# Attention block kernel: the value product of a head pair placed directly behind the scores of the next pair, the denominators one pair later

## The chip, the cores and the metric

The kernel runs on one core of one Trainium2 chip. The metric is the device time of one execution in microseconds (us), median of several runs. Engines are called TensorE (PE in the profile; PEld is its weight load), VectorE (DVE), ScalarE (ACT), GpSimd (POOL) and SyncE (SP, which only issues DMAs here).

## What is computed

Tokens x are 32 sequences of 256 rows with 128 features, 16 heads of 64. All is float32 in the reference.

```python
x = layernorm(tokens)
h = rmsnorm(x) * norm_w
q, k, v = h @ Wq, split(h @ Wkv)              # 16 heads of 64
q, k = q/|q| * (q_gamma+1)*8, k/|k| * (k_gamma+1)*8
sim = tanh(q @ k.T / 50) * 50 * 64**-0.5
out = softmax(sim) @ v
x1 = tokens + out @ Wo
y = gelu(layernorm(x1) @ sign(w1).T*alpha1 + b1) @ sign(w2).T*alpha2 + b2
result = x1 + y
```

## The kernel before, in words

The tokens are worked off in 16 groups of 512 (two sequences). One iteration of the main loop attends group g and, in the gaps between the attention products, prepares group g + 1 (projections) and finishes group g - 1 (output projection and feed-forward). Iteration 0 has nothing to finish and iteration 15 nothing to prepare; `first()` (lines 712 to 722) prepares group 0 and `last()` (743 to 757) finishes group 15.

An iteration has eight slots, one for each pair j of heads, and a slot has six places. `SLOTS` (lines 43 to 52) is written out by hand: it says which job stands at which place of which slot. A job is a piece of TensorE work that fills one of three PSUM banks of `work`; the bank is the place modulo 3 (`iteration_jobs`, line 90), so places 0 and 3 share a bank, 1 and 4, 2 and 5. Before TensorE starts a job it waits until the job before it in that bank has been copied out (`pe.wait_ge(work_taken[this.bank], this.turn)`, line 620). The jobs are:

- `qk` t: a 128-row tile of the queries (even t) or keys (odd t), three half-precision matmuls of 512 columns (line 632). ScalarE empties it: a square into `squares` (line 523) and then a copy into `raw` (line 546 for even t, line 544 for odd t), and the copy frees the bank.
- `v` t: a tile of the values, three such matmuls (line 637), copied by ScalarE (line 536).
- `ss` i: sums over squares (line 643). It waits for the squares of its four `qk` tiles (line 641). VectorE empties it.
- `pv` i: the value product of head pair i (line 652), 16 instructions; VectorE copies it into `o_sb` (line 895).
- `x`, `ta`, `t2`, `ty`: transposes; `wo`: output projection (line 613), which waits for the four `divide` steps of VectorE (line 875); `h`: feed-forward, emptied by ScalarE's Gelu (line 552); `y`: second layer (line 677).

Behind place 0 of slot j TensorE does the scores of pair j (line 695, 16 instructions on 64-row halves of the array) into a PSUM tile of their own. Before place 5 it does the denominators of pair j - 1 (line 708, eight instructions on 32-column quarters), from the key sums that GpSimd makes of the exponentials (line 477). In slot 0 these are those of pair 7 of the group before. VectorE then takes the reciprocal of all eight pairs' denominators, and SP sends it out to DRAM and back, spread over partitions (`dens`), for the four `divide` steps.

ScalarE works the same slot in its own order, written at lines 583 to 592; `takes` empties those jobs at the named places of `SLOTS` that are ScalarE's (`qk`, `v`, `h`), whatever they are:

```python
for j in range(PAIRS):
    gelus_first = j == PAIRS - 1
    takes(j, [0, 1] if gelus_first else [0])
    tanh(j, 0)
    takes(j, [] if gelus_first else [1])
    tanh(j, 1)
    takes(j, [2])
    exp(j, 0)
    exp(j, 1)
    takes(j, [3, 4, 5])
```

VectorE goes through the places as well (lines 953 to 985): at each it empties the job there if it is VectorE's, then does what stands at that place besides (`unit_vectors(j + 1)` at place 0, the work of `VECTOR_WORK`).

Of the kernel before, what the change touches and what calls it, by code (L numbers as in the profile page):

```python
# [10 lines left out]
GROUPS = BATCH * SEQ // TOK  # L11
NTT = TOK // P
PAIRS = HEADS // 2
# [24 lines left out]
PREP, FIN, NORM = "prep", "fin", "norm"  # L38
BANKS = 3
PLACES = 6  # L40
SCORES_AFTER, DENOMINATORS_BEFORE = 0, 5

SLOTS = [
    [(PREP, "x", 0), (PREP, "qk", 0), (PREP, "qk", 1), (FIN, "pv", 7), (PREP, "v", 0), (PREP, "v", 1)],
    [(PREP, "qk", 2), (PREP, "qk", 3), (PREP, "qk", 12), (NORM, "pv", 0), (PREP, "v", 2), (PREP, "ss", 0)],
    [(PREP, "qk", 13), (PREP, "qk", 14), (PREP, "qk", 15), (NORM, "pv", 1), (PREP, "v", 3), (PREP, "ss", 3)],
    [(PREP, "qk", 4), (PREP, "qk", 5), (FIN, "wo", 0), (NORM, "pv", 2), (PREP, "v", 4), None],
    [(FIN, "ta", 0), (PREP, "qk", 6), (PREP, "qk", 7), (NORM, "pv", 3), (PREP, "qk", 8), (PREP, "qk", 9)],
    [(PREP, "ss", 1), (PREP, "qk", 10), (PREP, "qk", 11), (NORM, "pv", 4), (PREP, "ss", 2), (FIN, "t2", 0)],
    [(PREP, "v", 5), (PREP, "v", 6), (NORM, "pv", 5), (FIN, "h", 0), (FIN, "h", 1), (FIN, "h", 2)],  # L50
    [None, (FIN, "h", 3), (PREP, "v", 7), (NORM, "pv", 6), (FIN, "y", 0), (FIN, "ty", 0)],
]
# [31 lines left out]
def slot_jobs(slot, prep, fin):  # L84

    keep = {NORM: True, PREP: prep, FIN: fin}
    return [[job] if job is not None and keep[job[0]] else [] for job in SLOTS[slot]]
# [52 lines left out]
def job_of(g, kind, i, prep=True, fin=True):  # L140

    if isinstance(g, int) and g == 0:
        return Job(AT_0.jobs[kind, i])
    return Job((AT_1 if prep else AT_1_ENDING).jobs[kind, i], g - 1)


def last_job(kind, i):
    return Job(AT_LAST.jobs[kind, i])
# [33 lines left out]
def build(nc, x, wq, wkv, wo, w1, w2, vectors, sel32, out):  # L182
# [8 lines left out]
    with ExitStack() as ctx:  # L191
# [410 lines left out]
        def _(pe):  # L602
# [9 lines left out]
            def wo_step(j, parity, bank):  # L612
                return nc.tensor.matmul(bank, wo_sb[:, j, :], o_sb[:, o_place(j, parity), :], start=(j == 0),  # L613
                                        stop=(j == PAIRS - 1))
# [69 lines left out]
            def scores(g, j, s, kt):  # L684
                if s == 0 and kt == 0:

                    pe.wait_ge(units_ready, g * PAIRS + (j + 1))
                if kt == 0 and not (isinstance(g, int) and g == 0 and j == 0):

                    pe.wait_ge(scores_taken, g * (2 * PAIRS) + (2 * j + s - 1))  # L690
                for e in range(2):
                    own = slice(e * DH, (e + 1) * DH)
                    c = (e * KT + kt) * SEQ
                    keys = units[j % 2][own, 1, s * SEQ + kt * P:s * SEQ + (kt + 1) * P]
                    mm = nc.tensor.matmul(score[:, s, c:c + SEQ], keys, units[j % 2][own, 0, s * SEQ:(s + 1) * SEQ],  # L695
                                          start=True, stop=True)
                if kt == KT - 1:
                    mm.then_inc(scores_full, 1)

            def denominators(g, j):  # L700
                if j == 0 and not (isinstance(g, int) and g == 0):
                    pe.wait_ge(rden_ready, g)

                pe.wait_ge(sums_ready, g * (2 * PAIRS) + (2 * j + 2))
                for s in range(2):
                    for e in range(2):
                        q = 32 * (2 * e + s)
                        mm = nc.tensor.matmul(den_ps[q:q + 32, 0:SEQ], den_sel[:, j, :], key_sums[j % 2][:, s, e, :],  # L708
                                              start=(j == 0), stop=(j == PAIRS - 1))
                mm.then_inc(den_done, 1)  # L710
# [13 lines left out]
            def iteration(g, b, prep, fin):  # L724
                def find(kind, i):
                    return job_of(g, kind, i, prep, fin)

                for j in range(PAIRS):
                    for place, part in enumerate(slot_jobs(j, prep, fin)):
                        if place == DENOMINATORS_BEFORE:  # L730
                            if j:
                                denominators(g, j - 1)
                            elif not (isinstance(g, int) and g == 0):
                                denominators(g - 1, PAIRS - 1)
                        for kind_of, kind, i in part:
                            group = {NORM: g, PREP: g + 1, FIN: g - 1}[kind_of]
                            job(find(kind, i), find, kind, i, group, b if kind_of == NORM else 1 - b)
                        if place == SCORES_AFTER:
                            for s in range(2):
                                for kt in range(KT):  # L740
                                    scores(g, j, s, kt)

            def last():
                alone = score[:, 0, 0:TOK]
                for kind, i in LAST:
                    if kind == "wo":

                        pe.wait_ge(scores_taken, GROUPS * 2 * PAIRS)
                        for j in range(PAIRS):
                            if j % 2 == 0:  # L750
                                pe.wait_ge(o_divided, (GROUPS - 1) * 4 + (j // 2 + 1))
                            step = wo_step(j, 1, alone)
                        step.then_inc(work_full, 1)
                        continue
                    job(last_job(kind, i), last_job, kind, i, GROUPS - 1, 1)
                    if kind == "pv":
                        denominators(GROUPS - 1, PAIRS - 1)

            run(pe, first, iteration, last)


# [292 lines left out]
```

## Time and profile before

| | us |
|---|---|
| median of 3 runs | 1284.28 (1274.25 to 1284.98) |
| the profiled execution | 1273.51 |
| its span, first to last instruction | 1271.7 |
| TensorE busy | 1162.2 (91%) |
| ScalarE busy | 918.8 (72%) |
| VectorE busy | 704.3 (55%) |
| GpSimd busy | 478.1 (38%) |
| mean granted TensorE clock | 0.977 of full speed |

Every view below is of the one profiled execution. In a timeline row the first number is the start in us from the beginning of the span, the second the length in us of the piece, then the engine, the line of the kernel, the operation, what it writes and reads with shapes, and how many instructions are merged in the row. A bracket at the end gives the time for which the engine stood idle just before, and which instruction released it. Matmuls are pipelined, so the length of a row overlaps the next row; the step from one row's start to the next one's is what a piece costs TensorE.

### The profile page before, as it was taken

The page shows a single profiled execution, that of the slowest core. Times are in us where ns is not written, and L with a number is a line of the kernel's source. Part 1 is how long each engine was busy: PE and PEld are TensorE (multiplying, and loading weights), DVE is VectorE, ACT ScalarE, POOL GpSimd, SP SyncE. Part 2 cuts the span into 40 slices and gives each one's busy share as a digit, 9 for nine tenths or more (in the row PEclk, how much of TensorE's full clock was granted, in tenths as well). Part 3 has the DMA queues.
Part 4 walks back from the last instruction along what each step waited for, and adds up shares of the span by engine and source line. Part 5 has one row for each costly group of instructions (what it writes and reads, how often), then busy time and mean ns, then how long its engine had stood idle before and what let it go on. Part 6 is the DMA issues. An engine that isn't in the chain of part 4 may idle for free.

```text
span 1271.7 us, 20253 instructions
## 1 busy us (share of the span) xinstructions
PE 1162.2 (91%) x7560; PEld 566.3 (45%) x7560; DVE 704.3 (55%) x937; ACT 918.8 (72%) x1251; POOL 478.1 (38%) x551
## 2 busy tenths in 40 slices
PE   5897989999999999999999999999999999997765
PEld 1344444444444444444444444444444444444332
DVE  5654555665556566555656555565654656554532
ACT  6796677876867787686788867678777778875340
POOL 0343524344352533435253352534325343333410
PEclk9998999999999999999999999999999999998888
DMA  3325335171533507143350713426062342606221
GB/s 108 110 50 133 76 95 140 38 179 35 137 81 96 138 31 186 34 124 94 89 144 26 182 44 101 117 66 167 18 166 67 101 116 65 159 19 158 68 58 35
DMA packets 78447, 122.44 MB, mean 96 GB/s; under 512 B 7952, under 2 KB 34576, under 8 KB 78352
## 3 DMA queue, kind: packets, MB, share of 16 engines
q1 hardware_dynamic: 77536, 120.36, 36.7%
q8 instruction: 62, 1.02, 0.3%
q10 hardware_dynamic: 816, 0.80, 0.2%
q14 instruction: 33, 0.27, 0.1%
HBM read 111.95 MB, written 9.18 MB: 95 GB/s over the span
## 4 chain that ended last, share of the span: by engine, by line
PE 61%; DVE 14%; DMA 10%; ACT 10%; issue 4%; SPq 1%; POOL 1%; DVEq 0%; ACTq 0%; POOLq 0%
PE score L695 13%; PE work L652 11%; PE work L632 9%; PE work L613 9%; DMA dens<-den_rows 6%; PE work L637 5%; DVE o_sb L875 4%; PE work L677 4%; PE work L643 4%; DVE units L867 3%; PE den_ps L708 3%; ACT probs L575 2%; ACT hid L552 2%; ACT probs L580 2%; DMA norms<-norm_rows 1%
## 5 line engine op out<-in xcount | busy, mean ns | idle before, releaser
L477 POOL TENSOR_TENSOR key_sums<-probs 128x512 f32<-128x512 f32 x256 | 355.8, 1412 | 603.3 <-ACT probs L580 602.2
L575 ACT ACTIVATE probs<-score 128x1024 f32<-128x1024 f32 x256 | 262.4, 1033 | 142.4 <-PE score L695 142.2
L695 PE MATMUL score<-units 64*128 64x256 f32 x2048 | 266.7, 402 | 33.9 <-DVE units L867 33.9
L580 ACT ACTIVATE probs<-probs 128x1024 f32<-128x1024 f32 x256 | 258.8, 1075 | 0.2
L652 PE MATMUL work<-probs,v_sb 128*64 128x256 f32 x2048 | 249.6, 386 | 0.0
L695 PEld LDWEIGHTS score<-units 64*128 64x128 f32 x2048 | 194.3, 193 | 107.0 <-issue 49.5
L895 DVE COPY o_sb<-work 128x512 f32<-128x512 f32 x128 | 88.4, 690 | 232.8 <-PE work L652 232.7
L867 DVE TENSOR_TENSOR units<-raw,norms 128x1024 f32<-128x1024 f32 x128 | 186.9, 1460 | 18.6 <-DMA norms<-norm_rows 18.6
L523 ACT ACTIVATE squares<-work 128x512 f32<-128x512 f32 x256 | 156.4, 611 | 50.1 <-PE work L632 49.3
L652 PEld LDWEIGHTS work<-probs,v_sb 128*64 128x64 f32 x2048 | 135.8, 137 | 114.4 <-issue 59.0
L536 ACT ACTIVATE v_sb<-work 128x512 f32<-128x512 f32 x128 | 76.6, 616 | 109.4 <-PE work L637 109.2
L613 PE MATMUL work<-o_sb,wo_sb 128*128 128x512 f32 x240 | 108.4, 605 | 11.5 <-DVE o_sb L875 11.5
L875 DVE TENSOR_TENSOR o_sb<-o_sb,dens 128x1024 f32<-128x1024 f32 x64 | 88.5, 1383 | 43.9 <-DMA dens<-den_rows 41.4
L632 PE MATMUL work<-xT_hi,w_hi 128*128 128x512 f16 x256 | 99.8, 390 | 1.9 <-DVE xT_lo L887 1.7
L632 PE MATMUL work<-xT_lo,w_hi 128*128 128x512 f16 x256 | 97.9, 382 | 0.0
L632 PE MATMUL work<-xT_hi,w_lo 128*128 128x512 f16 x256 | 97.8, 382 | 0.0
L448 POOL TENSOR_TENSOR mom<-stat 128x4 f32<-128x4 f32 x32 | 32.9, 1029 | 157.1 <-DVE stat L918 128.2
L546 ACT ACTIVATE raw<-work,small 128x512 f32<-128x512 f32 x128 | 89.6, 700 | 0.0
L708 PE MATMUL den_ps<-key_sums,consts 128*32 128x256 f32 x1024 | 81.8, 390 | 1.0 <-POOL key_sums L477 1.0
L544 ACT ACTIVATE raw<-work 128x512 f32<-128x512 f32 x128 | 78.8, 616 | 0.0
L613 PEld LDWEIGHTS work<-o_sb,wo_sb 128*128 128x128 f32 x240 | 45.0, 193 | 70.1 <-issue 70.1
L643 PE MATMUL work<-squares,consts 128*32 128x512 f32 x512 | 67.5, 598 | 6.4 <-ACT squares L523 6.4
(89 smaller groups left out, 1076.9 us busy)
## 6 DMA issues: line engine op xcount, KB each, us to landing
norms<-norm_rows SPq DMA_DIRECT2D x256, 256.0 KB, 4.9
dens<-den_rows SPq DMA_DIRECT2D x128, 256.0 KB, 4.4
norm_rows<-rnorm SPq DMA_DIRECT2D x17, 256.0 KB, 2.0
x_in<-in_tokens_dram SPq DMA_DIRECT2D x16, 256.0 KB, 3.7
residual<-in_tokens_dram SPq DMA_DIRECT2D x16, 256.0 KB, 2.8
out_dram<-out_sb SPq DMA_DIRECT2D x16, 256.0 KB, 2.3
probs<-in_Wkv_dram SPq DMA_DIRECT2D x2, 512.0 KB, 7.1
den_rows<-rden SPq DMA_DIRECT2D x64, 8.0 KB
```

The source lines that it names most:

```text
L477: nc.gpsimd.tensor_tensor(key_sums[b][:, s, :, :], tiles[:, :, 0, :], tiles[:, :, 1, :], ALU.add)\
L523: return nc.scalar.activation(squares[:, n % SQUARES, :], work[:, job.bank, :], ACT.Square)
L575: nc.scalar.activation(probs[j % 2][s][:, :], score[:, s, :], ACT.Tanh, scale=1.0 / SOFTCLAMP).then_inc(scores_taken, 1)
L580: nc.scalar.activation(probs[j % 2][s][:, :], probs[j % 2][s][:, :], ACT.Exp, scale=SOFTCLAMP * DH ** -0.5).then_inc(probs_ready, 1)
L613: return nc.tensor.matmul(bank, wo_sb[:, j, :], o_sb[:, o_place(j, parity), :], start=(j == 0), stop=(j == PAIRS - 1))
L632: mm = nc.tensor.matmul(bank, w[:, col:col + P], xt[:, :], start=(s == 0), stop=(s == 2))
L643: mm = nc.tensor.matmul(bank[32 * c:32 * c + 32, :], sum_sel[:, i, :], squares[:, rank(4 * i + c, group) % SQUARES, :], start=True, stop=True)
L652: mm = nc.tensor.matmul(bank[e * DH:(e + 1) * DH, s * SEQ:(s + 1) * SEQ], v_sb[parity][:, s * KT + kt, (2 * i + e) * DH:(2 * i + e + 1) * DH],
L695: mm = nc.tensor.matmul(score[:, s, c:c + SEQ], keys, units[j % 2][own, 0, s * SEQ:(s + 1) * SEQ], start=True, stop=True)
L708: mm = nc.tensor.matmul(den_ps[q:q + 32, 0:SEQ], den_sel[:, j, :], key_sums[j % 2][:, s, e, :], start=(j == 0), stop=(j == PAIRS - 1))
L867: nc.vector.tensor_tensor(units[j % 2][:, :, :], raw[:, t:t + 2, :], norms[j % 2][:, :, :], ALU.mult)\
L875: nc.vector.tensor_tensor(o, o, dens[k % 2][:, :, :, :], ALU.mult).then_inc(o_divided, 1)
```

## The change

`pv` moves in slots 0 to 5 to the place directly behind the scores: to place 1 in slots 0, 1, 2, 4 and 5 (in slot 3 it stays behind `wo`, in slots 6 and 7 where it was). The jobs that stood at places 1 and 2 of those slots move to places 2 and 3. The denominators of pair i - 1 now stand directly behind the value product of pair i, so one slot later than before; those of pair 7 stay before place 5 of slot 0. `last()` does the denominators of pairs 6 and 7 behind the value product of pair 7. The loops of ScalarE, VectorE and GpSimd are not edited; they follow `SLOTS`.

```diff
-SCORES_AFTER, DENOMINATORS_BEFORE = 0, 5
+SCORES_AFTER, LAST_DENOMINATORS_BEFORE = 0, 5
 
 SLOTS = [
-    [(PREP, "x", 0), (PREP, "qk", 0), (PREP, "qk", 1), (FIN, "pv", 7), (PREP, "v", 0), (PREP, "v", 1)],
-    [(PREP, "qk", 2), (PREP, "qk", 3), (PREP, "qk", 12), (NORM, "pv", 0), (PREP, "v", 2), (PREP, "ss", 0)],
-    [(PREP, "qk", 13), (PREP, "qk", 14), (PREP, "qk", 15), (NORM, "pv", 1), (PREP, "v", 3), (PREP, "ss", 3)],
+    [(PREP, "x", 0), (FIN, "pv", 7), (PREP, "qk", 0), (PREP, "qk", 1), (PREP, "v", 0), (PREP, "v", 1)],
+    [(PREP, "qk", 2), (NORM, "pv", 0), (PREP, "qk", 3), (PREP, "qk", 12), (PREP, "v", 2), (PREP, "ss", 0)],
+    [(PREP, "qk", 13), (NORM, "pv", 1), (PREP, "qk", 14), (PREP, "qk", 15), (PREP, "v", 3), (PREP, "ss", 3)],
     [(PREP, "qk", 4), (PREP, "qk", 5), (FIN, "wo", 0), (NORM, "pv", 2), (PREP, "v", 4), None],
-    [(FIN, "ta", 0), (PREP, "qk", 6), (PREP, "qk", 7), (NORM, "pv", 3), (PREP, "qk", 8), (PREP, "qk", 9)],
-    [(PREP, "ss", 1), (PREP, "qk", 10), (PREP, "qk", 11), (NORM, "pv", 4), (PREP, "ss", 2), (FIN, "t2", 0)],
+    [(FIN, "ta", 0), (NORM, "pv", 3), (PREP, "qk", 6), (PREP, "qk", 7), (PREP, "qk", 8), (PREP, "qk", 9)],
+    [(PREP, "ss", 1), (NORM, "pv", 4), (PREP, "qk", 10), (PREP, "qk", 11), (PREP, "ss", 2), (FIN, "t2", 0)],
     [(PREP, "v", 5), (PREP, "v", 6), (NORM, "pv", 5), (FIN, "h", 0), (FIN, "h", 1), (FIN, "h", 2)],
     [None, (FIN, "h", 3), (PREP, "v", 7), (NORM, "pv", 6), (FIN, "y", 0), (FIN, "ty", 0)],
 ]
...
                     for place, part in enumerate(slot_jobs(j, prep, fin)):
-                        if place == DENOMINATORS_BEFORE:
-                            if j:
-                                denominators(g, j - 1)
-                            elif not (isinstance(g, int) and g == 0):
-                                denominators(g - 1, PAIRS - 1)
+                        if (j, place) == (0, LAST_DENOMINATORS_BEFORE) and not (isinstance(g, int) and g == 0):
+                            denominators(g - 1, PAIRS - 1)
                         for kind_of, kind, i in part:
                             group = {NORM: g, PREP: g + 1, FIN: g - 1}[kind_of]
                             job(find(kind, i), find, kind, i, group, b if kind_of == NORM else 1 - b)
+                            if kind == "pv" and i:
+                                denominators(group, i - 1)
...
                     if kind == "pv":
+                        denominators(GROUPS - 1, PAIRS - 2)
                         denominators(GROUPS - 1, PAIRS - 1)
```

## Rows read from the trace of the kernel before

**Rows 1.** Busy time, one group: stretch, length, PE, PEld, DVE, ACT, POOL, clock, DMA.

```profile
333.00:407.10 74.10, 71.21 (x472) 34.69 (x472) 42.81 (x58) 57.20 (x78) 30.17 (x34) 1.00 0.40 101
```

**Rows 2.** Timeline of TensorE, slot 0 of one iteration.

```profile
407.11 2.00 PE L695 MATMUL score<-units 64*128 64x256 f32 x16 [1.48 <-DVE units L867]
409.04 0.39 PE L632 MATMUL work<-xT_hi,w_hi 128*128 128x512 f16 x1
...
410.44 1.95 PE L652 MATMUL work<-probs,v_sb 128*64 128x256 f32 x16
412.32 0.39 PE L637 MATMUL work<-w_hi,xT_hi 128*128 128x512 f16 x1
...
413.07 0.64 PE L708 MATMUL den_ps<-key_sums,consts 128*32 128x256 f32 x8
413.64 0.39 PE L637 MATMUL work<-w_hi,xT_hi 128*128 128x512 f16 x1
...
415.04 2.00 PE L695 MATMUL score<-units 64*128 64x256 f32 x16
```

**Rows 3.** Timeline of ScalarE in the same slot.

```profile
408.29 1.02 ACT L575 ACTIVATE probs<-score 128x1024 f32<-128x1024 f32 x1 [4.67 <-PE score L695]
...
409.90 0.60 ACT L523 ACTIVATE squares<-work 128x512 f32<-128x512 f32 x1 [0.58 <-PE work L632]
...
410.39 0.68 ACT L546 ACTIVATE raw<-work,small 128x512 f32<-128x512 f32 x1
...
410.96 1.03 ACT L575 ACTIVATE probs<-score 128x1024 f32<-128x1024 f32 x1
411.87 0.61 ACT L523 ACTIVATE squares<-work 128x512 f32<-128x512 f32 x1
...
412.35 0.62 ACT L544 ACTIVATE raw<-work 128x512 f32<-128x512 f32 x1
...
412.82 2.03 ACT L580 ACTIVATE probs<-probs 128x1024 f32<-128x1024 f32 x2
...
414.72 1.11 ACT L536 ACTIVATE v_sb<-work 128x512 f32<-128x512 f32 x2
```

**Rows 4.** Timeline of TensorE: the scores of slots 4, 5, 6, then 2, 3.

```profile
371.12 2.00 PE L695 MATMUL score<-units 64*128 64x256 f32 x16
...
379.40 2.00 PE L695 MATMUL score<-units 64*128 64x256 f32 x16
...
387.57 2.00 PE L695 MATMUL score<-units 64*128 64x256 f32 x16
...
423.18 2.00 PE L695 MATMUL score<-units 64*128 64x256 f32 x16
...
431.32 2.00 PE L695 MATMUL score<-units 64*128 64x256 f32 x16
```

**Rows 5.** Timeline in iteration 0: a job held by a bank not yet copied.

```profile
47.09 0.68 ACT L546 ACTIVATE raw<-work,small 128x512 f32<-128x512 f32 x1
...
47.83 0.39 PE L637 MATMUL work<-w_hi,xT_hi 128*128 128x512 f16 x1 [0.62 <-ACT raw L546]
```

**Rows 6.** Timeline of TensorE at the end of slot 5: sums of squares, transposes.

```profile
384.91 1.07 PE L643 MATMUL work<-squares,consts 128*32 128x512 f32 x8 [0.23 <-ACT squares L523]
...
386.34 0.65 PE L667 MATMUL work<-consts,residual 128*128 128x128 f32 x4
```

**Rows 7.** Timeline of TensorE in iteration 15: scores with the value product behind them.

```profile
1161.74 2.00 PE L695 MATMUL score<-units 64*128 64x256 f32 x16
1163.67 1.95 PE L652 MATMUL work<-probs,v_sb 128*64 128x256 f32 x16
```

**Rows 8.** Timeline of TensorE, end of slot 7: the transposes behind the second layer.

```profile
404.57 0.63 PE L681 MATMUL work<-consts,turning 128*128 128x128 f32 x4 [0.43 <-DVE turning L903]
```

**Rows 9.** Waits: engine, line, releaser: us in total, times, longest.

```profile
PE work L613 <- DVE o_sb L875: 11.5, 14, 4.7
```

**Rows 10.** Timeline of TensorE: slot 0 of a group with a slow start.

```profile
630.63 3.65 PE L695 MATMUL score<-units 64*128 64x256 f32 x16 [1.48 <-DVE units L867]
```

## The prediction, made before the changed kernel was timed

> **What bounds the kernel now.** I read the busy time by stretches first. A settled group takes 74.1 us, of which TensorE is busy 71.2 and ScalarE 57.2 [rows 1]. So TensorE sets the time and ScalarE has 17 us of slack per group, but only as an average over the group. The timelines of both engines in one slot show why that slack is usable today. In slot 0 the scores take 407.11 to 409.04 = 1.93, two `qk` jobs 1.40, the value product 1.88, one `v` job 0.75, the denominators 0.57, two `v` jobs 1.40: scores to scores 7.93 with no wait [rows 2]. ScalarE in the same slot does tanh, square and copy of the first `qk`, second tanh, square and copy of the second `qk`, both exponentials, then the `v` copies [rows 3]. Both `qk` jobs are thus emptied before the exponentials, while TensorE is in the value product. A small piece of the trace shows the price where no other work is between: in iteration 0 a job stood 0.62 for its bank, and began 0.06 after ScalarE's copy ended (47.09 + 0.68 to 47.83) [rows 5].
>
> **What the diff does to that order.** Moving `pv` to place 1 pushes two ScalarE jobs from places 1 and 2 to places 2 and 3. ScalarE's loop is not edited: it empties place 1 between the two tanh, place 2 behind the second tanh, and places 3 to 5 behind both exponentials. So after the change one `qk` is emptied before the exponentials and the other behind them, and nothing is left for ScalarE while TensorE does the value product. Place 3 has the bank of place 0 of the next slot, so TensorE, which runs in order, is held there with the next scores queued behind.
>
> **The chain, step by step.** All times from the start of a slot's scores. The two tanh are done at 1.18 (408.29 - 407.11) + 2 x 0.91 (410.96 to 411.87) = 3.00. TensorE does scores 1.93, value product 1.88, denominators 0.57, and starts the first `qk` at 4.38. ScalarE's square of it starts 0.86 later (409.04 to 409.90); then copy after 0.49, next after 0.57, exponentials 1.90 (412.82 to 414.72), second square 0.48, second copy 0.62, and 0.06 to TensorE [rows 2, 3, 5]. That is 4.98: the bank of place 3 is free at 9.36. With an odd tile first the steps are 0.86 + 0.48 + 0.47 + 1.90 + 0.49 + 0.68 + 0.06 = 4.94. A job that needs only the second square can start after 0.86 + 0.49 + 0.57 + 1.90 + 0.61 + 0.06 = 4.49. One more `qk` or `v` costs 0.65, plus 0.10 where a tiled block follows (0.75 for one, 1.40 for two) [rows 2].
>
> - Slot 0: TensorE could begin the next slot's `qk` at 4.38 + 3 x 0.65 + 0.10 + 0.57 + 0.65 = 7.65; the bank is free at 9.36. Next scores at 10.11, against 7.93: +2.18.
> - Slot 1 has no denominators, so the first `qk` starts at 3.81 and the bank is free at 8.75; scores at 9.50, against 8.14 (415.04 to 423.18) [rows 2, 4]: +1.36.
> - Slot 2: `ss` 3 at place 5 needs the square of the `qk` of place 3: 4.38 + 4.49 = 8.87 (TensorE is there at 6.43). The sums take 0.96: from 384.91 to the transposes at 386.34 is 1.43, which holds denominators of 0.57, and leaving the tiled block costs 0.10 more [rows 2, 6]. Then a `qk`, 0.75: 10.58, against 8.14: +2.44.
> - Slot 4: `ss` 1 at place 0 of slot 5 waits for the bank, 9.36 + 0.96 = 10.32, against 8.28 (371.12 to 379.40) [rows 4]: +2.04.
> - Slot 5: `ss` 2 now directly follows its last `qk` and waits until 8.87; TensorE is there at 5.78, a wait of 3.1 where it was 0.23 [rows 6]. With 0.96 and the 1.23 from the transposes to the scores (386.34 to 387.57): 11.06, against 8.17: +2.89.
> - Slot 6: one entry into a tiled block less, 0.10, but slot 7's first `h` waits for a Gelu timed from ScalarE, so nothing.
> - Slot 7: the denominators lay in the shade of VectorE's step between `y` and `ty`, where TensorE was still idle 0.43 [rows 8]. Ahead of `y` they cost their 0.57.
> - Slot 3 gains: `wo` waited 11.5 us in 14 groups for the divided outputs, 0.82 each [rows 9]. Slots 0 to 2 are now 6 us longer, and the reciprocal starts at nearly the same distance into slot 0, so that wait goes; one entry less, 0.10. Together -0.92.
>
> Sum: 2.18 + 1.36 + 2.44 + 2.04 + 2.89 + 0.57 - 0.92 = +10.6 per group, and 14 full groups give +148. Iteration 0 has slots 1, 2, 4 and 5 alike (8.7), and slot 0 without a value product, where I take 0.6: +9.3. The end has the denominators of pairs 6 and 7 behind the last value product and slot 7 as above: +1.5. Nothing is added on VectorE, GpSimd or SP. VectorE copies the value product earlier, at about 4.7, before its bank is wanted at 5.7. GpSimd's key sums of pair j need the denominators of pair j - 2, done early in slot j, before the exponentials of pair j.
>
> The clock is the unknown term. In the shown group the scores behind the 1.48 wait of slot 0 took 2.00; in another, same wait, 3.65, at 1.2 GHz instead of 2.4 [rows 2, 10], and three groups of the 14 went like that: 1.65 each. Every group now gets waits of 3.1, 2.4, 2.1, 1.9 and 1.7, and the thin stretch ahead of slot 0 is longer by the 0.57 that denominators filled. Bounds: no fall at all (the three go too, -5), or falls at four places in each of 14 groups (4 x 14 x 1.65 - 5 = +87). I take nine more falls than now, nearer the lower end, as most of the old 1.48 waits caused none: +15. Sum against the profiled execution: 1273.5 + 148 + 9.3 + 1.5 + 15 = 1447. That execution is 10.8 below the median of the three runs, near the fastest; I add nothing for that.
>
> **A rule weighed against this.** Two `qk` jobs between scores and value product cost 1.40 and not 1.30, one 0.75 and not 0.65: 0.10 for entering a tiled block [rows 2]. Scores with the value product behind them take 1.93, as with a `qk` behind them [rows 2, 7], so the leaving is paid in any case and only entries are saved. The Trainium skill (TensorEngine Tiling (Array Packing), section Key Properties) says that changing the tiling mode drains the engine; by that rule alone the change is a gain, as it packs the tiled blocks together. The trace agrees on the direction, at 0.10 a change. That is the rival below.
>
> **Rivals.**
> Not slower: ScalarE's copies stay hidden and only TensorE's own order counts. Entries into tiled blocks from half-precision jobs fall from 19 to 12 per group (-0.70); three places where denominators and sums of squares were neighbours in one mode part (+0.33, at 0.11 each: the 0.10 again and rounding); slot 7 +0.57; `wo` -0.82: -0.6 per group, some -9: 1264. For it: ScalarE's 17 us of slack [rows 1]. Against it: ScalarE's order, in which the exponentials stand ahead of place 3. It decides if the bank of place 3 is free within 3.3 of the first `qk`'s start, not 4.98. Chance 0.04.
> The clock falls wherever TensorE waits over 2 us, and at slot 0: 1432 + 87 = 1519. For it: the slow start shown came behind a shorter wait [rows 10]. Against it: most of those waits left the clock alone, and the new ones have dense work ahead of them. Chance 0.09.
> Half the price: ScalarE enters a slot with nothing left to do and makes up in it what the slot before lost, so that waits come in every second slot: 1273.5 + 79 = 1353. Against it: its first new work in each slot still waits for the scores (1.18) and then for the `qk` behind the denominators. Chance 0.07.
>
> **How the numbers follow.** The forecast (a wait of 1.7 to 3.1 in five slots of each group, 1447) has 0.80. The range reaches down to 1416, where all terms are a tenth smaller and the clock never falls, and up to 1490, half of the way between the forecast and every place falling. No change that can be told (within 1%, about what a measurement of this kernel can tell from none) 0.03, faster by over 1% 0.01, slower 0.96.
>
> **What would show it.** In the profile after: TensorE waits with ScalarE's `raw` copies as releaser, about 5.8 per group at the places 0 of slots 1, 2 and 5, and with `squares` as releaser about 5.5 per group in slots 2 and 5; scores to scores of 10.1, 9.5, 10.6, 10.3 and 11.1 in slots 0, 1, 2, 4, 5; ScalarE's wait for the first `qk` of about 2.2 in each of these; the wait of `wo` near zero; TensorE's busy time nearly the same and its share under 82%. The forecast is wrong if those places show no wait, or if the slots are longer by other releasers (VectorE's units, GpSimd's key sums, the `dens` DMA).

## The result, and the profile after

The changed kernel takes 1495.17 us (median of 4 runs, 1489.36 to 1506.81) against 1279.26 for the kernel before. The ratio is 1.170, 95% interval 1.160 to 1.180: slower, as forecast, but by more than the range allowed (1416 to 1490). The profiled execution took 1493.88 with a span of 1492.1, 220.4 more than before.

First the page of the kernel after, its line of busy times:

```profile
PE 1222.6 (82%) x7560; PEld 593.2 (40%) x7560; DVE 701.7 (47%) x937; ACT 924.3 (62%) x1251; POOL 481.3 (32%) x551
```

TensorE is busy 60 us longer with the same 7560 instructions (1162.2 before). Waits alone can't do that: some matmuls ran slower. The mean granted clock is 0.935 of full speed, 0.977 before.

The waits of the kernel after (who waited for whom: us in total, times, longest):

```profile
PE work L643 <- ACT squares L523: 85.3, 33, 3.1
...
PE work L643 <- ACT raw L544: 30.6, 15, 2.0
PE work L632 <- ACT raw L546: 27.6, 15, 1.8
PE work L632 <- ACT raw L544: 23.3, 15, 2.0
...
PE work L681 <- DVE turning L903: 15.9, 16, 1.0
...
PE work L613 <- DVE o_sb L875: 4.5, 1, 4.5
```

The first four rows are the waits that were forecast: TensorE stands for ScalarE's squares (slots 2 and 5) and for its copies out of the bank of place 3 (at place 0 of slots 1, 2 and 5; in slot 5 the job that waits there is sums of squares), 167 us in all. The wait of `wo` is gone but for the last iteration [rows 9], and the transposes behind `y` wait 1.0 where it was 0.43 [rows 8].

Slot 2 of one iteration of the kernel after, timeline of TensorE and ScalarE:

```profile
319.56 2.00 PE L695 MATMUL score<-units 64*128 64x256 f32 x16
...
321.48 1.95 PE L652 MATMUL work<-probs,v_sb 128*64 128x256 f32 x16
323.36 0.64 PE L708 MATMUL den_ps<-key_sums,consts 128*32 128x256 f32 x8
...
323.93 0.39 PE L632 MATMUL work<-xT_hi,w_hi 128*128 128x512 f16 x1
...
324.79 0.60 ACT L523 ACTIVATE squares<-work 128x512 f32<-128x512 f32 x1 [2.12 <-PE work L632]
...
325.86 2.00 ACT L580 ACTIVATE probs<-probs 128x1024 f32<-128x1024 f32 x2
...
327.75 0.60 ACT L523 ACTIVATE squares<-work 128x512 f32<-128x512 f32 x1
...
328.49 1.94 PE L643 MATMUL work<-squares,consts 128*32 128x512 f32 x8 [2.44 <-ACT squares L523]
...
330.36 0.61 PE L632 MATMUL work<-xT_hi,w_hi 128*128 128x512 f16 x1
...
331.75 2.07 PE L695 MATMUL score<-units 64*128 64x256 f32 x16
```

This is to be read against [rows 2, 3]. ScalarE stands 2.12 for the first `qk`, squares and copies it, does both exponentials, and only then the second square. TensorE waits 2.44 for it; the forecast had 2.44 (8.87 less 6.43). But then the sums of squares take 1.94 and a half-precision matmul 0.61, where a `qk` matmul took 0.39 [rows 2] and the sums 1.07 [rows 6]. The stretches around that wait say why (stretch, length, busy time of PE, PEld, DVE, ACT, POOL with instructions, granted clock, DMA share, GB/s):

```profile
326.00:328.40 2.40, 0.05 (x1) 0.00 (x0) 1.21 (x2) 2.40 (x4) 1.35 (x2) 1.00 0.71 202
328.40:330.40 2.00, 1.91 (x9) 0.28 (x10) 0.00 (x0) 0.92 (x2) 1.84 (x6) 0.53 0.96 223
```

TensorE stood still in the first of them at full clock and got 0.53 in the next, so nearly all of it at 1.2 GHz. Such a drop of the granted clock is called a fall below. It does not always come there: in one iteration in which the clock fell a wait earlier, the scores of slot 2 are slow and the sums behind the same 2.44 are not.

```profile
229.33 0.45 PE L632 MATMUL work<-xT_hi,w_hi 128*128 128x512 f16 x1 [1.84 <-ACT raw L546]
...
230.57 3.15 PE L695 MATMUL score<-units 64*128 64x256 f32 x16
...
240.65 1.06 PE L643 MATMUL work<-squares,consts 128*32 128x512 f32 x8 [2.44 <-ACT squares L523]
```

Two groups, from the scores of one slot 0 to those of the next:

```profile
208.90:300.00 91.10, 77.16 (x474) 37.83 (x474) 42.95 (x58) 57.60 (x78) 30.66 (x34) 0.93 0.32 82
...
750.40:837.00 86.60, 72.69 (x472) 35.08 (x472) 42.74 (x58) 57.46 (x78) 30.46 (x34) 0.98 0.34 86
```

A group took 74.1 with 71.2 busy at clock 1.00 [rows 1]. Now one takes 86.6 to 91.3, and those at the lower clock are the longer ones; the same work makes TensorE busy 72.7 in one and 77.2 in the other.

### The profile page after: what moved, and what is told of

Same layout as the page of the kernel before. It is cut to its first block, busy times and chain, and to the rows that moved or that the text cites. A ratio compares the mean times of both kernels' runs of the same rounds, so it can differ in the third digit from the quotient of the medians.

```text
span 1492.1 us, 20253 instructions
## 1 busy us (share of the span) xinstructions
PE 1222.6 (82%) x7560; PEld 593.2 (40%) x7560; DVE 701.7 (47%) x937; ACT 924.3 (62%) x1251; POOL 481.3 (32%) x551
## 4 chain that ended last, share of the span: by engine, by line
PE 64%; ACT 19%; issue 8%; DVE 5%; DMA 3%; POOL 0%; SPq 0%; DVEq 0%; POOLq 0%
PE score L695 16%; PE work L652 14%; PE work L632 8%; ACT probs L580 8%; PE work L613 7%; PE work L643 4%; PE work L677 4%; PE den_ps L708 4%; PE work L637 3%; ACT squares L523 3%; ACT raw L546 3%; ACT hid L552 2%; ACT raw L544 2%; DVE units L867 1%; ACT L552 1%
## 5 line engine op out<-in xcount | busy, mean ns | idle before, releaser
L477 POOL TENSOR_TENSOR key_sums<-probs 128x512 f32<-128x512 f32 x256 | 360.3, 1428 | 890.5 <-ACT probs L580 714.5
L575 ACT ACTIVATE probs<-score 128x1024 f32<-128x1024 f32 x256 | 253.3, 1022 | 166.1 <-PE score L695 165.7
L695 PE MATMUL score<-units 64*128 64x256 f32 x2048 | 292.0, 431 | 32.4 <-DVE units L867 32.4
L695 PEld LDWEIGHTS score<-units 64*128 64x128 f32 x2048 | 211.1, 211 | 119.8 <-issue 52.0
L867 DVE TENSOR_TENSOR units<-raw,norms 128x1024 f32<-128x1024 f32 x128 | 175.2, 1370 | 13.5 <-DMA norms<-norm_rows 13.5
L643 PE MATMUL work<-squares,consts 128*32 128x512 f32 x512 | 82.4, 717 | 116.0 <-ACT squares L523 85.3
L893 DVE SCALAR_TENSOR_TENSOR sumsq<-work,sumsq 128x512 f32<-128x512 f32 x48 | 33.2, 691 | 203.3 <-PE work L643 203.3
L632 PE MATMUL work<-xT_hi,w_lo 128*128 128x512 f16 x256 | 101.7, 397 | 0.0
L875 DVE TENSOR_TENSOR o_sb<-o_sb,dens 128x1024 f32<-128x1024 f32 x64 | 83.4, 1304 | 20.6 <-DMA dens<-den_rows 20.5
L632 PEld LDWEIGHTS work<-xT_hi,w_hi 128*128 128x128 f16 x256 | 24.9, 97 | 153.0 <-issue 53.3
```

Source lines behind the costliest of these rows:

```text
L477: nc.gpsimd.tensor_tensor(key_sums[b][:, s, :, :], tiles[:, :, 0, :], tiles[:, :, 1, :], ALU.add)\
L575: nc.scalar.activation(probs[j % 2][s][:, :], score[:, s, :], ACT.Tanh, scale=1.0 / SOFTCLAMP).then_inc(scores_taken, 1)
L632: mm = nc.tensor.matmul(bank, w[:, col:col + P], xt[:, :], start=(s == 0), stop=(s == 2))
L643: mm = nc.tensor.matmul(bank[32 * c:32 * c + 32, :], sum_sel[:, i, :], squares[:, rank(4 * i + c, group) % SQUARES, :], start=True, stop=True)
L867: nc.vector.tensor_tensor(units[j % 2][:, :, :], raw[:, t:t + 2, :], norms[j % 2][:, :, :], ALU.mult)\
```

## Experiments

### ScalarE's exponentials ahead of both copies

```diff
-                    takes(j, [2])
+                    exps_first = j in (0, 1, 2, 4, 5)
+                    takes(j, [] if exps_first else [2])
                     exp(j, 0)
                     exp(j, 1)
-                    takes(j, [3, 4, 5])
+                    takes(j, [2, 3, 4, 5] if exps_first else [3, 4, 5])
```

> The changed kernel with one edit on ScalarE alone: in slots 0, 1, 2, 4 and 5 both exponentials are done ahead of the jobs of places 2 and 3, in the time in which ScalarE stood idle for the first qk. Theory (the place of the value product costs nothing itself; the loss is ScalarE's order, exponentials between the copies of place 2 and place 3, and the clock falls that its waits bring): the chain from the first qk to the second copy shrinks from 4.98 to about 3.1, TensorE's waits for ScalarE fall from about 10.9 us a group to about 2.5, falls of the clock become rare, time about 1300 (1285 to 1320). Rival (the packing of the tiled blocks or the later denominators cost something of their own): stays above 1430.

Measured: 1319.11, ratio 1.032 (1.030 to 1.034). So 176 of the 216 us went with an edit of ScalarE's order alone, TensorE's order left as changed. Slot 2 of this run, ScalarE and the sums of squares:

```profile
363.87 2.00 ACT L580 ACTIVATE probs<-probs 128x1024 f32<-128x1024 f32 x2
...
366.10 0.60 ACT L523 ACTIVATE squares<-work 128x512 f32<-128x512 f32 x1 [0.23 <-PE work L633]
366.59 0.68 ACT L546 ACTIVATE raw<-work,small 128x512 f32<-128x512 f32 x1
367.16 0.60 ACT L523 ACTIVATE squares<-work 128x512 f32<-128x512 f32 x1
...
367.91 1.06 PE L644 MATMUL work<-squares,consts 128*32 128x512 f32 x8 [0.55 <-ACT squares L523]
```

The exponentials now fill the 2.1 in which ScalarE stood, only one copy stands between the two squares, and the wait is 0.55 in place of 2.44. The packing of the tiled blocks (the jobs that use halves or quarters of the array: scores, value products, denominators, sums of squares) and the later denominators are both still in this run, and 40 of the 216 us are left, so they are not what costs most. The time is 19 above the 1300 expected. A group without a fall takes 76.6, which is 2.5 over 74.1 or 35 us in 14 groups; 1.1 of the 2.5 is in slot 5 (9.27, before 8.17), where the sums still wait up to 1.2 for a square. And the falls did not become rare: in 7 of the 13 iterations from 2 to 14 the scores of slot 0 started at 1.2 GHz, where it was 3 in the kernel before. Two groups of this run, the first with such a start:

```profile
264.80:343.10 78.30, 72.64 (x472) 35.86 (x472) 44.66 (x58) 57.51 (x78) 29.31 (x34) 0.98 0.37 95
888.10:964.70 76.60, 71.26 (x472) 34.85 (x472) 44.86 (x58) 57.41 (x78) 30.37 (x34) 1.00 0.38 97
```

### The two halves of the change

The denominators alone: the loop of the changed kernel with the old `SLOTS`.

```diff
 SLOTS = [
-    [(PREP, "x", 0), (FIN, "pv", 7), (PREP, "qk", 0), (PREP, "qk", 1), (PREP, "v", 0), (PREP, "v", 1)],
+    [(PREP, "x", 0), (PREP, "qk", 0), (PREP, "qk", 1), (FIN, "pv", 7), (PREP, "v", 0), (PREP, "v", 1)],
...
```

> The kernel before with the second half of the change alone: the denominators of pair i - 1 behind the value product of pair i, jobs at their old places. Theory: three joins with the sums of squares lost (+0.33), three entries saved (-0.30), 0.23 of the wait for squares covered, 0.57 in slot 7 out of the shade of VectorE: +0.4 us a group, time about 1279, within 1% of before. Rival (the later denominators hold up GpSimd's key sums or VectorE's reciprocal, and with them the group): slower by over 3%, above 1310.

Measured: 1282.59, ratio 1.003 (1.001 to 1.005). No hold-up of GpSimd or VectorE. What the move costs most is seen at the end of slot 7:

```profile
250.65 3.70 PE L677 MATMUL work<-hid,sgn2T 128*128 128x512 f32 x8
255.35 0.63 PE L681 MATMUL work<-consts,turning 128*128 128x128 f32 x4 [1.00 <-DVE turning L903]
```

In the kernel before, the denominators stood in that step, and 0.43 was still idle behind them [rows 8]:

```profile
399.87 3.70 PE L677 MATMUL work<-hid,sgn2T 128*128 128x512 f32 x8
403.50 0.64 PE L708 MATMUL den_ps<-key_sums,consts 128*32 128x256 f32 x8
```

The step from `y` to the transposes is 4.70 either way (399.87 to 404.57 before). Ahead of `y` their 0.57 is paid. The other slots make up for part of it: from slot 0 to slot 0 without slot 3, whose length varies, the sum is 60.63 against 60.21, the +0.4 a group that was expected.

The places alone: the old loop with the new `SLOTS`.

```diff
 SLOTS = [
-    [(PREP, "x", 0), (PREP, "qk", 0), (PREP, "qk", 1), (FIN, "pv", 7), (PREP, "v", 0), (PREP, "v", 1)],
+    [(PREP, "x", 0), (FIN, "pv", 7), (PREP, "qk", 0), (PREP, "qk", 1), (PREP, "v", 0), (PREP, "v", 1)],
...
```

> The kernel before with the first half of the change alone: value product at place 1, denominators of pair j - 1 still before place 5. Theory: all the five waits stand; the first qk starts 0.57 earlier in slots 0, 2 and 4 as no denominators are ahead of it, slot 7 keeps its shade, together about 2.4 us a group less than the changed kernel: about 1460, falls of the clock about as many. Rival (the denominators behind the value product are what costs): near 1280.

Measured: 1441.11, ratio 1.127 (1.124 to 1.129). Three quarters of the loss, 162 of 216 us, is in the places alone. The denominators alone cost 4; the other 50 come only with both, as the denominators behind the value product start the first `qk` 0.57 later and so lengthen its waits, and as more falls come. The time is 19 lower than expected. Its waits:

```profile
PE work L643 <- ACT squares L523: 76.8, 33, 3.1
...
PE work L681 <- DVE turning L903: 7.4, 16, 1.0
```

The slots came out as reckoned (9.51, 9.51, 10.11 and 9.76 for slots 0, 1, 2 and 4 from the starts of the scores), so what was off is "as many" falls: slot 2, whose wait is now shorter by 0.57, had its 10.11 in most groups and no fall. From iteration 1 to 14 the clock fell in slot 5 in all 14, in or just behind slot 2's sums in 4, and at the start of slot 0 in 6 of the 13 from 2 on: 24 places, where the kernel after has 33 by the same count.

### TensorE kept busy in its waits

```diff
+            FILL = {("ss", 3): 19, ("ss", 2): 25, ("qk", 13): 15, ("ss", 1): 17, ("ty", 0): 8}
+            def keep_busy(count, reciprocals, alone=False):
+                if count and reciprocals:
+                    pe.wait_ge(rden_ready, reciprocals)
+                for _ in range(count):
+                    nc.tensor.matmul(den_ps[:, SEQ:2 * SEQ], w_hi[:, 0:P], sgn1T[:, 0:SEQ], start=alone, stop=alone)
...
+                            if not (isinstance(g, int) and g == 0):
+                                keep_busy(FILL.get((kind, i), 0), g if kind_of == PREP else g - 1, (kind, i) == ("qk", 13))
                             job(find(kind, i), find, kind, i, group, b if kind_of == NORM else 1 - b)
...
                         if place == SCORES_AFTER:
+                            if j == 0 and not (isinstance(g, int) and g == 0):
+                                keep_busy(12, g - 1)
```

> The changed kernel with idle matmuls (half precision, 256 columns, into an unused half of the denominators' bank) filled into TensorE's waits: 15, 19, 17 and 25 ahead of the waiting jobs of slot 2 place 0, slot 2 place 5, slot 5 place 0 and slot 5 place 4, 8 ahead of the transposes of slot 7, 12 ahead of the scores of slot 0. Each fill is shorter than the wait that it stands in, so the waits keep their length. Theory (39 falls of the clock in 14 groups, where 12 were reckoned with, make up the 48 us by which the prediction missed): the clock stays at 2.4 GHz in the groups, mean above 0.97, time about 1437 (1430 to 1450). Rival (the miss is in the length of the waits, and the clock costs little): 1480 or above.

Measured: 1432.09, ratio 1.120 (1.118 to 1.122). More work on TensorE made the kernel 63 us faster. Slot 2 and a whole group of this run:

```profile
317.57 2.24 PE L706 MATMUL den_ps<-sgn1T,w_hi 128*128 128x256 f16 x19
...
320.18 1.07 PE L643 MATMUL work<-squares,consts 128*32 128x512 f32 x8 [0.36 <-ACT squares L523]
321.18 0.39 PE L632 MATMUL work<-xT_hi,w_hi 128*128 128x512 f16 x1
```

```profile
291.60:376.70 85.10, 81.71 (x568) 44.15 (x568) 42.82 (x58) 57.37 (x78) 30.26 (x34) 1.00 0.33 88
```

One wait was left open: 1.5 at place 0 of slot 1, for a `raw` copy.

```profile
PE work L632 <- ACT raw L544: 23.3, 15, 2.0
```

The sums start as late after their `qk` as before, since ScalarE decides, but take 1.07 and not 1.94. All groups but the first of the 14 take 85.1 (85.05 to 85.07), at clock 1.00.

A smaller fill, shown against the one above, leaves the three shorter waits and the start of slot 0 open as well:

```diff
-            FILL = {("ss", 3): 19, ("ss", 2): 25, ("qk", 13): 15, ("ss", 1): 17, ("ty", 0): 8}
+            FILL = {("ss", 3): 19, ("ss", 2): 25}
...
-                            if j == 0 and not (isinstance(g, int) and g == 0):
-                                keep_busy(12, g - 1)
```

> The changed kernel with idle matmuls in the two longest waits alone (19 in slot 2 and 25 in slot 5, ahead of the sums of squares). Theory (a fall comes from the stretch that TensorE stands still, longest waits first; falls at slot 0's scores, about 8 in 14 groups, and behind the 2.0 wait of slot 5, 3 in 14, are their own): slot 2 at 10.7 and the end of slot 5 as with all waits filled, slot 0 still long in half of the groups, time about 1449 (1440 to 1458). Rival (the falls pull one another along, and the rest go with the longest ones): about 1433. Other rival (the falls move to the unfilled waits): above 1465.

Measured: 1452.72, ratio 1.137 (1.131 to 1.143), the time that the theory gave, but not with its falls. Two of its groups:

```profile
470.60:555.70 85.10, 75.92 (x516) 39.17 (x516) 43.95 (x58) 57.37 (x78) 29.24 (x34) 1.00 0.34 88
727.40:815.70 88.30, 79.19 (x516) 40.99 (x516) 42.84 (x58) 57.60 (x78) 30.36 (x34) 0.96 0.33 84
```

Seven of the 14 groups have no fall with those waits open (85.06 to 85.31); six take 86.6 to 88.4, and the first 91.2. Slot 0 started slow in 4 of 13 iterations, not in half; in 4 of 14 the scores of slot 2 did, behind the open 1.84, and in 4 the first sums of slot 5 were slow, behind the open 2.04. These 12 places, and a longer slow start of iteration 1, cost 21.2 us over the run with the larger fill. So the shorter waits let the clock fall in some groups and not in others. Slot 0 had 8 such starts in the kernel after, so some went with the filled waits, as the first rival had it.

### A version that beats both

Since places cost and the packing gives 0.10 an entry, the denominators were packed only where that saves something, with every job at its old place:

```diff
...
-                        if place == DENOMINATORS_BEFORE:
+                        if place == DENOMINATORS_BEFORE and (j in (1, 2, 6, 7) or not find_pv(j, prep, fin)):
                             if j:
                                 denominators(g, j - 1)
...
                             job(find(kind, i), find, kind, i, group, b if kind_of == NORM else 1 - b)
+                            if kind == "pv" and j in (0, 3, 4, 5):
+                                denominators(group, i)
```

(`find_pv` asks whether the slot has a value product at all.)

> The kernel before, jobs at their old places, with the denominators of the same pair directly behind the value product in slots 0, 3, 4 and 5 only, where that saves an entry into a tiled block (0.10 each in slots 0, 3 and 4) or covers the wait for squares (0.30 in slot 5, as measured with the denominators moved alone); in slots 1 and 2 they keep their neighbour in the same tiling mode, in slots 6 and 7 their old place. Theory (an entry is worth 0.10, ScalarE's order untouched): -0.6 us a group, -8 in all, ratio 0.993. Rival (entries are hidden by something else): ratio 1.000.

Measured: 1266.65, ratio 0.991 (0.987 to 0.994). The end of slot 3:

```profile
440.18 1.95 PE L652 MATMUL work<-probs,v_sb 128*64 128x256 f32 x16
442.06 0.64 PE L708 MATMUL den_ps<-key_sums,consts 128*32 128x256 f32 x8
442.63 0.39 PE L637 MATMUL work<-w_hi,xT_hi 128*128 128x512 f16 x1
```

Value product 1.88, denominators 0.57, as in [rows 2], and the `v` job that stood between them enters no tiled block any more. Slots 0 and 4 are 0.11 shorter than before (7.82 and 8.17), which is the entry; slot 5 is 0.30 shorter (7.87), which is the covered wait for the squares. So the entries are about half of what the version gains in a group.

The same version with idle matmuls ahead of the scores of slot 0:

```diff
...
                         if place == SCORES_AFTER:
+                            if j == 0 and not (isinstance(g, int) and g == 0):
+                                keep_busy(12)
```

> The kernel of the run e5 with 12 idle matmuls ahead of the scores of slot 0 in each iteration but the first, in the 1.48 wait for VectorE's units. Theory (three or more falls of the clock a run at that place, 1.65 each, are avoided): 5 to 8 us less than e5, ratio 0.988, groups of the same length to 0.1 us. Rival (the clock falls there for another reason, or the idle matmuls run past the wait): as e5 or slower.

Measured: 1260.91, ratio 0.986 (0.983 to 0.989), the fastest of all. The fill and the scores behind it:

```profile
401.29 1.47 PE L702 MATMUL den_ps<-sgn1T,w_hi 128*128 128x256 f16 x12
402.93 2.00 PE L695 MATMUL score<-units 64*128 64x256 f32 x16 [0.17 <-DVE units L878]
```

From iteration 2 to 14 the scores wait 0.17 in place of 1.48 and take 2.00, never 3.65 as in [rows 10]. Its six runs lie within 2.6 us (1259.37 to 1261.93); the seven without the fill spread over 13.5. The groups were not as even as expected: from iteration 2 to 14 they run from 73.2 to 74.6, as slot 3 still waits now and then for the divided outputs.

The same fill on the kernel before, with no other edit:

> The kernel before with the 12 idle matmuls ahead of the scores of slot 0 alone. Theory: the three falls go, 5 to 8 us, ratio 0.995, and its runs lie closer together than those of the kernel before. Rival: ratio 1.000.

Measured: 1272.44, ratio 0.995 (0.993 to 0.997), with no fall at slot 0 from iteration 2 to 14. Its twelve runs lie within 6.2 us, the eighteen of the kernel before within 16.5.

## Why the prediction was right in direction and wrong in size

The waits held: ScalarE's order puts the exponentials between the copies of places 2 and 3, and TensorE waits. The slots, from the starts of the scores, without falls of the clock (the run with the larger fill):

| slot | before | forecast | measured |
|---|---|---|---|
| 0 | 7.93 | 10.11 | 10.08 |
| 1 | 8.14 | 9.50 | 9.51 |
| 2 | 8.14 | 10.58 | 10.69 |
| 4 | 8.28 | 10.32 | 10.33 |
| 5 | 8.17 | 11.06 | 11.16 |
| 6 and 7 | 19.54 | 20.11 | 20.11 |

Term by term, between the scores of slot 0 in iterations 1 and 15 (14 groups): before 1048.2, after 1251.8, with the larger fill 1192.3.

- Waits and order: forecast +148. Measured 1192.3 - 1048.2 = 144.1, and 5 more for the three falls that the 1048.2 holds: +149. Slot 3 gained what was said, the wait of `wo`.
- **The clock, the step that failed.** "I take nine more falls than now, nearer the lower end, as most of the old 1.48 waits caused none: +15." Measured: 1251.8 - 1192.3 = 59.5, less the 5 of before: +54.5, 39 more than taken. The trace after has falls at the start of slot 0 in 8 of the 13 iterations from 2 to 14; in slot 2 in all 14 from 1 on, 11 behind the 2.44 wait and 3 behind the 1.84 ahead of the slot's scores; and in slot 5 behind the 3.1 wait in 8, in three of these at its start too, behind the 2.0. These are 33 places at 1.8 each, where three and nine more at 1.65 were reckoned; TensorE's busy time, said to stay nearly the same, rose by 60. The number was judged by waits of 1.48, of which 3 in 13 let the clock fall, and the argument that the new waits have dense work ahead of them did not hold: ahead of the 2.44 wait TensorE does half-precision jobs without a gap, and the clock fell behind it in 11 of 14.
- Iteration 0: +9.3 forecast, +13.2 measured up to the scores of iteration 1. Its slot 0 took 9.60 against 7.31 before, as its first scores ran at 1.2 GHz, its slot 2 took 12.11 where 10.58 was reckoned, with a fall as well, and its first scores began 1.0 later.
- The end: +1.5 forecast, +3.6 measured.

Together 144.1 + 59.5 + 13.2 + 3.6 = 220.4, the difference of the spans. The range was too narrow at its top: it left out the rival with a fall at four places of each group (1519). The result lies 48 above the forecast and 24 below that rival, which came nearer, though it counts 56 falls and not 33. The top of 1490 was a slip besides: half of the way from 1447 to 1519 is 1483.

The not-slower rival fell because it took ScalarE's 17 us of slack for cover. Its other half was sound: the Trainium skill's rule that a change of tiling mode drains the engine (TensorEngine Tiling (Array Packing), section Key Properties) agrees with the runs in direction: 0.10 for each entry. It is a small sum here, part of the 0.9% by which the version that packs only where it helps is faster. The rival by which half of the waits are made up in the next slot has nothing for it: each slot has its wait in each group.

## What to carry to other kernels

When a job is moved on one engine, follow it into the order of the engine that empties it: a place in a shared table is a place in every engine's program, and a long pair of instructions between two copies is a wait for a bank. A wait on TensorE can be dearer than its length, since what follows may run at half clock (1.8 us for each fall here); that second cost has to be counted per wait, and a few idle matmuls in the wait measure it, and can even pay. Slack of 17 us in a group of 74 was no cover at all for a wait of 2 us inside a slot.

## What the runs showed that was not expected

- 44 to 96 idle matmuls in each group took 1495 to 1453 and 1432. In the unchanged kernel 12 of them per group give 0.5%, and the spread of the runs goes from 16.5 to 6.2 us.
- The fall is not decided by the length of the wait alone. The 3.1 wait of slot 5 ended in one in 8 of 14 groups of the kernel after, and in 14 of 14 with the places alone. The 2.44 wait of slot 2 did in 11 of 14, and not in the three in which the clock had fallen one wait earlier. The 1.5 wait ahead of slot 1 ended in none. The 1.48 wait ahead of slot 0 ended in one in 3 of the 13 iterations from 2 to 14 before and in 8 of 13 after, with the wait itself unchanged; the denominators alone gave 4 and the places alone 6, so neither half brings the 8 by itself. With only the two longest waits filled, seven groups had no fall at any of the others. What decides between two groups with the same waits stays open; no run here was made to tell it.
